# Expert layer with a router: small per-batch jobs spread over the tiles, twelve batches on chip instead of six

### What is the reference?

```python
x = x + conv_ref(ln_c(x), Wq, Wk, Wv, gamma, beta)        # windowed attention
t = x.reshape(4, 192 * 128, 128)                          # tokens of 128 values
n = layernorm(t, eps=1e-5)
probs = softmax(n @ router_w + router_b)                  # 8 experts
top_p, top_i = top_k(probs, 2)
top_p = top_p / sum(top_p)
expert_out = einsum('bnd,edc->bnec', n, expert_w) + expert_b
t = t + einsum('bnk,bnkc->bnc', top_p, take_along_axis(expert_out, top_i))
```

### What was edited?

Twelve batches are on chip instead of six (the two turned parts stay at six), so that the loop turns 8 times with 96 slots. The statistics and the normalising are done one tile per slot. The two turnings stand four slots apart, the logits are made in four parts, and the choice's 14 steps lie in 11 slots, at e = 2 and, where a slot holds two, at e = 3 (before: two a slot in 7 slots, at e = 0 and 2). The first half's subtraction (`lower_half`) goes from e = 1 to e = 3. The logits have two buffers. GpSimd computes variances and scales in different slots. The jobs start 53 slots ahead of the expert work instead of 35, and loads run 9 batches ahead instead of 5.

```diff
-RING = 6
+RING = 12
+TURNED = 6
-AUX_JOBS = (("turn0", 22), ("turn1", 22), ("logits", 19))
+AUX_JOBS = (("turn0", 35), ("turn1", 31), ("logits", 30))
-CHOOSE_LEAD, CHOOSE_STEPS, STEPS_A_SLOT = 10, 14, 2
-TWO = 2 * TILES
-GAP_LEAD = 6
-STATS_LEADS = ((35, (0, 1, 2, 3)), (34, (4, 5, 6, 7)))
-SCALES_LEAD = 33
-NORM_LEADS = ((27, (0, 1, 2)), (26, (3, 4, 5)), (25, (6, 7)))
-FIRST = -35
-LOADS_AHEAD = 5
+LOGITS_LEADS = (30, 29, 28, 26)
+CHOOSE_LEADS = (17, 16, 14, 14, 13, 12, 10, 9, 9, 8, 6, 5, 4, 4)
+CHOOSE_STEPS = len(CHOOSE_LEADS)
+GROUP = 2
+MANY = GROUP * TILES
+GAP_LEAD = 8
+STATS_LEAD, VARIANCES_LEAD, SCALES_LEAD, NORM_LEAD = 53, 45, 43, 40
+FIRST = -STATS_LEAD
+LOADS_AHEAD = 9
...
                 def jobs(turn, slot, e):
-                    for i in range(CHOOSE_STEPS // STEPS_A_SLOT):
-                        b = batch_at(slot, CHOOSE_LEAD - i)
-                        if b is not None and b % 2 == 0 and e % 2 == 0:
-                            choose(turn, b, STEPS_A_SLOT * i + e // 2)
-                    b = batch_at(slot, LEAD["logits"])
+                    for step, lead in enumerate(CHOOSE_LEADS):
+                        b = batch_at(slot, lead)
+                        first = lead not in CHOOSE_LEADS[:step]
+                        if b is not None and b % GROUP == 0 and e == (2 if first else 3):
+                            choose(turn, b, step)
+                    b = batch_at(slot, LOGITS_LEADS[-1])
                     if b is not None and e == 3:
                         logits_of(turn, b)
-                    for lead, tiles in STATS_LEADS:
-                        b = batch_at(slot, lead)
+                    for t in range(TILES):
+                        b = batch_at(slot, STATS_LEAD - t)
                         if b is not None and e == 1:
-                            statistics(turn, b, tiles)
+                            statistics(turn, b, t)
                     b = batch_at(slot, LEAD["turn0"])
-                    if b is not None and e == 1:
+                    if b is not None and e == 3:
                         lower_half(turn, b, 0)
...
                 def statistics(turn, b, t):
+                    if t == 0:
                         wait(dve, scale_ready, RING * turn + b - 1)
                         dve.wait_ge(t_landed[b % RING], 16 * (turn + b // RING + 1))
-                    for t in tiles:
-                        last = dve.bn_stats(counts[:, b % 2, t, :], t_in[:, b % RING, t, :])
-                    last.then_inc(counted, 1)
+                    dve.bn_stats(counts[:, b % 2, t, :], t_in[:, b % RING, t, :]).then_inc(counted, 1)
```

More of the change, by code:

```diff
@@ L1031, in experts @@
         t_norm = sb("t_norm", [TILE, 2, TILES, D])
-        t_hi = sb("t_hi", [D, RING, TILES * TILE], F32R)
-        t_lo = sb("t_lo", [D, RING, TILES * TILE], F32R)
+        t_hi = sb("t_hi", [D, TURNED, TILES * TILE], F32R)
+        t_lo = sb("t_lo", [D, TURNED, TILES * TILE], F32R)
         part = sb("part", [TILE, PAIRS, 2, ON_DVE, D])
@@ L1047, in experts @@
         ident = sb("ident2", [128, 128])
-        number = sb("number", [TILE, TWO, E])
+        number = sb("number", [TILE, MANY, E])
         minus_half = sb("minus_half2", [TILE, TILES])
@@ L1052, in experts @@
         t_scale = sb("t_scale", [TILE, 2, 2, TILES])
[L1053 to L1059, removed]
+        logits_of_two = sb("logits", [TILE, 2, MANY, E])
+        top = sb("top", [TILE, TOP, MANY])
+        top_no = sb("top_no", [TILE, TOP, MANY])
+        equal = sb("equal", [TILE, MANY, E])
+        gap = sb("gap", [TILE, 4, MANY])
+        chosen = sb("chosen", [TILE, TOP, MANY, E])
+        gate = sb("gate", [TILE, RING // GROUP, MANY, E])
         ps_y = [[ctx.enter_context(nc.psum_tensor(f"ps_y{i}{j}", [TILE, 512], F32)) for j in range(2)]
@@ L1199, in turn_half @@
                     bank, ps = take(turn, b, f"turn{half}")
-                    pe.wait_ge(norm_done, RING * turn + b + 1)
+                    pe.wait_ge(norm_done, 2 * (RING * turn + b) + half + 1)
                     for t in range(HALF):
@@ L1203, in turn_half, with logits_by_token @@
                     mm.then_inc(aux_full[bank], 1)
-                def logits_by_token(turn, b):
-                    for half in range(2):
-                        turned, before = aux(turn, b, f"turn{half}")
+                def logits_by_token(turn, b, part):
+                    bank, ps = take(turn, b, "logits") if part == 0 else (aux(turn, b, "logits")[0], None)
+                    ps = ps_a[bank]
+                    if part % 2 == 0:
+                        turned, before = aux(turn, b, f"turn{part // 2}")
                         pe.wait_ge(aux_free[turned], before + 1)
-                    bank, ps = take(turn, b, "logits")
-                    for t in range(TILES):
+                    for t in (2 * part, 2 * part + 1):
                         cols = slice(t * TILE, (t + 1) * TILE)
                         for tt in (t_hi, t_lo):
-                            mm = pe.matmul(ps[:, t * 2 * E:(t + 1) * 2 * E], tt[:, b % RING, cols], r_parts[:],
+                            mm = pe.matmul(ps[:, t * 2 * E:(t + 1) * 2 * E], tt[:, b % TURNED, cols], r_parts[:],
                                            start=(tt is t_hi), stop=(tt is t_lo))
-                    mm.then_inc(aux_full[bank], 1)
+                    if part == 3:
+                        mm.then_inc(aux_full[bank], 1)
                 def expert_tile(turn, slot):
@@ L1226, in expert_tile @@
                             for b in range(2):
-                                mm = pe.matmul(ps_y[y][b][:], tt[:, slot // TILES, cols],
+                                mm = pe.matmul(ps_y[y][b][:], tt[:, slot // TILES % TURNED, cols],
                                                w[:, 4 * b:4 * b + 4, :].rearrange("p e c -> p (e c)"),
@@ L1238, in jobs @@
                         turn_half(turn, b, 1)
-                    b = batch_at(slot, LEAD["logits"])
-                    if b is not None:
-                        logits_by_token(turn, b)
+                    for part, lead in enumerate(LOGITS_LEADS):
+                        b = batch_at(slot, lead)
+                        if b is not None:
+                            logits_by_token(turn, b, part)
                 for slot in range(FIRST, 0):
@@ L1256, in full, with normalise @@
                     return bank, ps_a[bank]
-                def normalise(turn, b, tiles):
-                    act.wait_ge(scale_ready, RING * turn + b + 1)
-                    for t in tiles:
-                        last = act.activation(t_norm[:, b % 2, t, :], t_in[:, b % RING, t, :], ACT.Identity,
-                                              scale=t_scale[:, b % 2, 0, t:t + 1], bias=t_scale[:, b % 2, 1, t:t + 1])
-                    if TILES - 1 in tiles:
+                def normalise(turn, b, t):
+                    if t == 0:
+                        act.wait_ge(scale_ready, RING * turn + b + 1)
+                    last = act.activation(t_norm[:, b % 2, t, :], t_in[:, b % RING, t, :], ACT.Identity,
+                                          scale=t_scale[:, b % 2, 0, t:t + 1], bias=t_scale[:, b % 2, 1, t:t + 1])
+                    if t % HALF == HALF - 1:
                         last.then_inc(norm_done, 1)
@@ L1267, in upper_half @@
                     bank, ps = full(turn, b, f"turn{half}")
-                    act.activation(t_hi[:, b % RING, half * 512:(half + 1) * 512], ps[:], ACT.Copy
+                    act.activation(t_hi[:, b % TURNED, half * 512:(half + 1) * 512], ps[:], ACT.Copy
                                    ).then_inc(hi_done, 1)
                 def gap_exponential(turn, b):
-                    act.wait_ge(gap_ready, RING // 2 * turn + b // 2 + 1)
+                    act.wait_ge(gap_ready, RING // GROUP * turn + b // GROUP + 1)
                     act.activation(gap[:, 1, :], gap[:, 0, :], ACT.Exp).then_inc(gap_exp, 1)
@@ L1280, in weigh @@
                     wait(act, summed[p], before)
-                    if slot % TWO == 0:
-                        act.wait_ge(gate_step, CHOOSE_STEPS * (RING // 2 * turn + slot // TWO + 1))
+                    if slot % MANY == 0:
+                        act.wait_ge(gate_step, CHOOSE_STEPS * (RING // GROUP * turn + slot // MANY + 1))
                     for e in range(ON_DVE, E):
@@ L1285, in weigh @@
                                               ps_y[y][1][:, (e - ON_DVE) * D:(e - ON_DVE + 1) * D], ACT.Copy,
-                                              scale=gate[:, slot // TWO, slot % TWO, e:e + 1])
+                                              scale=gate[:, slot // MANY, slot % MANY, e:e + 1])
                     last.then_inc(act_read[y], 1)
                 def jobs(turn, slot):
-                    for lead, tiles in NORM_LEADS:
-                        b = batch_at(slot, lead)
+                    for t in range(TILES):
+                        b = batch_at(slot, NORM_LEAD - t)
```

(57 more changed lines are left out.)

### Where does the old version spend its time?

How to read it: one execution, slowest core, us unless ns; L and a number is a source line. 1 busy time by engine, 2 the same in 40 slices (tenths; PEclk the granted TensorE clock), 3 DMA queues, 4 the chain that set the end, 5 groups by cost and what they waited for, 6 DMA issues and landing times. The chain is left out here.

```text
span 5251.8 us, 136837 instructions
## 1 busy us (share of the span) xinstructions
PE 4829.8 (92%) x38491; PEld 3599.9 (69%) x38491; DVE 3959.9 (75%) x9069; ACT 3782.5 (72%) x8406; POOL 3399.6 (65%) x6639
## 2 busy tenths in 40 slices
PE   3999999999999999999999999996898888988998
PEld 2677677776677777777777767774676666766776
DVE  4666676676667667766676767765999999999998
ACT  2777777777777777776777767775777777777777
POOL 5555555564555555555555555555888888888888
PEclk9999999999999999999999999997999999999999
DMA  3666676666666666666666667663111111111111
GB/s 76 160 169 156 159 172 163 165 158 158 166 159 166 167 158 163 164 162 161 162 159 167 160 157 171 161 162 100 65 63 59 65 65 65 65 65 65 63 65 61
DMA packets 342785, 678.47 MB, mean 129 GB/s; under 512 B 70124, under 2 KB 109288, under 8 KB 342056
## 3 DMA queue, kind: packets, MB, share of 16 engines
q1 hardware_dynamic: 334256, 668.28, 50.4%
q10 hardware_dynamic: 7800, 2.01, 0.2%
HBM read 172.57 MB, written 108.53 MB: 54 GB/s over the span
## 5 line engine op out<-in xcount | busy, mean ns | idle before, releaser
L684 DVE TENSOR_REDUCE neg_max<-ps_s 128x4 f32<-128x1024 f32 x975 | 1190.4, 1221 | 542.2 <-PE ps_s L385 534.8
L530 ACT ACTIVATE prob<-ps_t 128x1024 f32<-128x1024 f32 x972 | 995.0, 1024 | 478.9 <-PE ps_t L401 467.8
L1284 ACT ACTIVATE scaled<-ps_y,gate 128x128 f32<-128x128 f32 x3072 | 873.0, 377 | 358.3 <-PE ps_y L1227 321.0
L422 PE MATMUL ps_o<-prob,v_sb 128*32 128x256 f32 x7776 | 1027.7, 385 | 15.8 <-ACT prob L530 15.7
L1403 DVE SCALAR_TENSOR_TENSOR part<-ps_y,gate,part 128x128 f32<-128x128 f32 x2304 | 799.6, 347 | 47.5
L401 PE MATMUL ps_t<-st 97*128 97x256 f32 x3888 | 662.0, 292 | 38.5 <-DMA st<-max_rows 37.6
L1227 PE MATMUL ps_y<-e_hi,t_hi 128*128 128x512 f32 x1536 | 538.9, 432 | 167.5 <-DVE part L1403 163.8
L385 PE MATMUL ps_s<-st 96*128 96x256 f32 x3900 | 661.9, 292 | 31.6 <-DVE neg_max L684 20.1
L422 PE MATMUL ps_r<-prob,ones 128*32 128x256 f32 x5184 | 685.2, 385 | 0.0
L401 PEld LDWEIGHTS ps_t<-st 97*128 97x128 f32 x3888 | 544.1, 189 | 173.2 <-DMA st<-max_rows 76.8
L666 DVE SCALAR_TENSOR_TENSOR nat<-ps_w,qk_bias,nat 128x512 fp32r<-128x512 f32 x492 | 366.6, 745 | 369.8 <-ACT nat L569 369.8
(11 more groups left out here) (174 smaller groups left out, 11428.9 us busy)
## 6 DMA issues: line engine op xcount, KB each, us to landing
st<-nat SPq DMA_DIRECT2D x1312, 192.0 KB, 4.0
st<-nat SPq DMA_DIRECT2D x1312, 96.0 KB, 3.3
t_in<-mixed SPq DMA_DIRECT2D x101, 512.0 KB, 3.7
out_dram<-t_out SPq DMA_DIRECT2D x192, 256.0 KB, 2.0
y<-in_x_dram SPq DMA_DIRECT2D x152, 256.0 KB, 2.9
acc<-in_x_dram SPq DMA_DIRECT2D x148, 256.0 KB, 3.1
mixed<-acc SPq DMA_DIRECT2D x111, 256.0 KB, 2.5
mixed<-acc SPq DMA_DIRECT2D x185, 128.0 KB, 2.4
```

The lines of the kernel that those rows point to most:

```text
L422: mm = pe.matmul(bank[first:first + HD, cols], left, prob[:, h, half * SEQ:(half + 1) * SEQ], start=(half == 0), stop=(half == 1), tile_po ...
L530: act.activation(prob[:, 2 * pair:2 * pair + 2, :].rearrange("p h s -> p (h s)"), ps_t[:], ACT.Exp, scale=SCALE).then_inc(exp_done, 1)
L684: dve.tensor_reduce(neg_max[:, k % 2, 4 * pair:4 * pair + 4], ps_s[:].rearrange("p (a t) -> p a t", a=4), AX.X, ALU.max, negate=True).then ...
L1284: last = act.activation(scaled[:, p, slot % 2, e - ON_DVE, :], ps_y[y][1][:, (e - ON_DVE) * D:(e - ON_DVE + 1) * D], ACT.Copy, scale=gate[ ...
```

### How long did it take before?

| | before |
|---|---|
| time, median of 3 | 5260.58 us (5257.56 to 5261.36) |
| profiled execution: time, span | 5253.59 us, 5251.8 us |
| first expert matmul, from the span's start | 3640.86 us |
| VectorE's last set-up operation of the expert stage begins | 3604.57 us |
| 4200 to 4600 us: statistics, mean of one (L1320) | 280 ns, x192 |
| same stretch: addition in step 10 (L1369, 128x16), mean | 747 ns, x12 |
| same stretch: VectorE waiting for data of a load (L1320) | 4.0 us, 8 times |
| same stretch: VectorE idle, ended by nothing recorded (L1403) | 13.0 us, 8 times |

### What was expected?

VectorE was taken to set the pace of the expert stage, at 16.8 us a batch. The terms -58 - 24 + 25 + 12 gave -45 us, so 5216 us, 8 times in 10 between 5170 and 5258.

### Faster or slower?

New time over old: 0.9865, so faster.

The kernel after took 5196.82 us (median of 4 runs, 5183.53 to 5202.29) against 5260.97 us before (4 runs, 5257.56 to 5284.07). The ratio is 0.9865, 95% interval 0.9831 to 0.9899: 64 us faster. The profiled execution took 5195.2 us.

A forecast was written before the change was run, and what follows sets the result against it.

The forecast's parts named there:

- Statistics hidden between sums: Expert stage, VectorE: eight statistics put in singly cost about 0.7 us a batch instead of 1.3, saving about 58 us.
- Eight fewer starts of turns: Expert loop: 8 turns for 16, each start leaving VectorE idle for 2.96 us, so 24 us saved.
- Steps moved behind the last sum: VectorE, 96 batches: three choice steps per two batches and one subtraction per batch lose 0.1 us each, some 25 us.
- Longer run ahead: Before the first expert tile: grows from 35 to 53 slots, took 36 us, estimated 12 us more.
- Choice steps against GpSimd: Expert stage: where the choice's steps fall against POOL's additions could not be sized; it may take or give 30 us.
- The way to the other side: Steps and statistics meet POOL's additions oftener, statistics hide nothing, run ahead costs 20 us: about 5275 us; slower, chance 0.07.

### Why was the prediction right, and where its sum was off?

The forecast was 5216 us, 45 us less; the time is 5196.8 us, 64 us less. The bound was right: VectorE sets the pace of the expert stage. With 105 us taken out of its choice steps alone the loop lost 128 us. The expert loop, measured from the first expert matmul to the end, went from 1610.9 to 1535.7 us, 75 us less. The largest part, about 45 us, is VectorE's own order: what is left of the loop when held steps and waits are taken off went from 1437 to 1392 us. Its cause is the statistics that stand one by one between two sums that depend on each other: by whole tiles one costs 0.07 us there and cost 0.16 us in a group of four. With each statistic moved behind its tile's last sum, still one a tile, the kernel took 5320.6 us, 124 us more than the change, 87 us of it in this own order. So the even load of the tiles is not the cause, the place is. About 28 us are fewer starts of turns, 17 us are waits for loads that ended, and 16 us were given back in longer choice steps and waits for ScalarE: 45 + 28 + 17 - 16 = 74 of the 75.

Step by step:

- **Statistics hidden between sums, 58 us saved: confirmed in kind, the size open between 52 and 71 us.** The prediction's own rows gave 0.10 us for a single operation (starts 0.48 us apart for 0.38), so 0.8 us for eight and 48 us saved; it used 0.7 and 58. Whole tiles give 0.07 us (1.49 us against 1.42, medians of 262 and 210 tiles), and 8 x (0.163 - 0.071) x 96 = 71 us. With eight turns, loads nine ahead and then single statistics, and nothing else changed, VectorE's own order lost 52 us; one statistic of each batch stood beside a subtraction there. But the loop lost only 9.5 us by it, as VectorE then waited 47 us for GpSimd to free pair buffers. In the full change no such wait is left. That it is the splitting of GpSimd's variances and scales over two slots which removed it is not shown: put back together in the full change they cost 12 us, and not one wait for GpSimd came back.
- **Eight fewer starts of turns, 24 us saved: right in the full change (28 us), wrong as a cost by itself.** With eight turns and the jobs in the order of the kernel before, the kernel took 5271.9 us against 5265.4 before, because each start then kept PE idle for 4.2 to 5.9 us, its next matmuls ran at 0.50 of the clock, and VectorE waited nearly twice as long for each. In the full change PE's idle time there is 2.0 to 2.4 us and the clock stays at 1.00. Two 16 KB packets of the kind "instruction" begin before PE resumes in the first case and one in the second; that PE waits for them is likely and not tested, and why the new order needs one fewer stays open.
- **Waits for loads: left out of the sum.** The profile before had 4.0 us of them in 400, and the change moves loads from five to nine batches ahead. They were worth 17 us. Loads nine ahead, added to eight turns, shortened the loop by 48.5 us: 19 us of waits, 21 us of choice steps that came to lie better beside GpSimd, 4 us of shorter starts, and 4 us that no record names.
- **Steps moved behind the last sum, 25 us lost: about right.** By medians of the distances between starts, a subtraction adds 0.60 us behind the last sum and added 0.48 us between two sums, and a choice step 0.20 us for 0.08. At 0.12 us each, 96 subtractions and 144 steps are 29 us. Taken from the 71 us of the statistics this leaves 42 us, near the 45 us by which VectorE's own order became shorter.
- **Longer run ahead, 12 us lost: mis-sized.** It went from 36.3 to 38.0 us, although it is 18 slots longer; no run tells why.
- **Choice steps against GpSimd, up to 30 us either way: right in kind, and the larger cost.** It came to 7 us more over the loop, but only by where the steps fell: other orders gave 32 us less and 59 us more than the 105 us of before. With GpSimd's additions cut to one column every step of the choice fell to its bare time (a 128x16 addition from 724 to 174 ns) and the kernel took 5137.1 us. A held step ends just after GpSimd's addition: one began at 4304.14 and ended at 4305.03, GpSimd's ended at 4304.88. The Trainium skill, page "SBUF — State Buffer", section "Who interferes with whom", states that a VectorE instruction with two SBUF inputs contends with a GpSimd instruction that reads SBUF, and that one with at most one SBUF input, outside the two-port performance modes, does not. The traces agree: the maxima over one operand (276 and 278 ns with GpSimd's additions, 276 and 271 without) and the sums, whose second operand comes from PSUM (347 and 346 ns), last as long either way.

That the time missed the forecast by only 19 us is partly luck. By the profiled executions the expert stage became 73 us shorter where the sum had 45: 17 us of load waits, 10 us of run ahead that were not lost, 12 us more from VectorE's order and 4 us more from the starts, less 16 us of longer steps and waits for ScalarE. And the starts were worth their price only in the new order.

The loop's 75 us became 64 us of time. Part of the difference lies ahead of the loop: the attention and the set-up behind it, which the change does not touch, ended 15 us later in the profiled execution of the kernel after, and no row says why. The account rests on one profiled execution of each kernel, so parts of 10 us or less in it are weak.

The way to the other side that the prediction named was statistics that hide nothing, steps held oftener and a run ahead that costs 20 us, 5275 us in all. The kernel with each statistic behind its tile's last sum showed the first two, and took 5320.6 us: the danger was real and larger than priced.

### What carries over to other kernels?

On an engine with a chain of dependent operations, put independent work one piece at a time between two links, not in groups and not behind the last link, and judge it by the distance from start to start, over a whole tile, rather than by busy time. Price the start of a loop's turn in the new order, not only the number of turns, look for instruction packets in the DMA records around it, and read small waits for loads as a term of the sum whenever a change moves the loads. Where VectorE and GpSimd both read SBUF all the time, a schedule's phase is a cost of its own: sum the durations of the exposed operations in every variant, because an unrelated edit may move them by 50 us.

### What did the hardware show that was not expected?

- A start of a turn with twice the body was not the same cost as before: PE idle 5.66 us and then 0.50 of the clock with the jobs in the order of the kernel before, with two 16 KB instruction packets begun before PE resumed; 2.03 us and 1.00 in the new order, with one.
- The mean granted clock from 3700 to 5150 us went from 0.98 before to 1.00 after: in the kernel before it fell to 0.50 for a short while about once in a turn, after it never did inside the loop.
- GpSimd's two additions over the scaled experts cost VectorE 105 us of a 1611 us loop in the kernel before, through 17 operations for every two batches, while no wait in the profile names GpSimd: the held time is recorded as VectorE's busy time.
- With those additions cut, the waits for loads vanished too, though loads were not touched.
